# Attention block: softmax totals and the high halves of short units move to ScalarE, the engines' static orders are drawn up anew, and row chunks leave the head

### What is the reference?

```python
def attn(x):                                   # x: layernorm of the input, (1, 2048, 256)
    q = rms_norm((x @ Wq).reshape(1, 2048, 16, 128), gq)
    k = rms_norm((x @ Wk).reshape(1, 2048, 4, 128), gk)
    v = (x @ Wv).reshape(1, 2048, 4, 128)
    k, v = repeat(k, 4, axis=2), repeat(v, 4, axis=2)
    s = einsum('bqhd,bkhd->bhqk', q, k) * 128 ** -0.5
    s = where(causal, s, -inf)
    return einsum('bhqk,bkhd->bqhd', softmax(s), v).reshape(1, 2048, 2048) @ Wo

def ffn(x):
    return ((silu(x @ gate_w.T * gate_s) * (x @ up_w.T * up_s)) @ down_w.T) * down_s

x = x + attn(layernorm(x))
x = x + ffn(layernorm(x))
```

### What was edited?

ScalarE takes the totals: one operation for a beat of one score slot, two (`part`, `total`) for a beat of two. ScalarE also takes the high half of `p` in units of up to eight key tiles; longer units keep it on GpSimd. The scheduler's ranks become places in one sequence of beats (`place_of` with `AHEAD`), and it no longer starts certain VectorE and GpSimd steps (`PORT`) at the same time. Of the four row chunks of the head the later three are given places among the beats (`ROWS_DUE`), and their buffers lie elsewhere. The weights, the feed-forward weights and the second norm get places in the same sequence.

```diff
+PORT = {"dve": ("lo", "w_lo", "row_lo", "row_lo2", "norm", "norm2", "ff_lo", "ff_lo16", "gains"),
+        "pool": ("hi", "k_gain", "k_lo")}
+AHEAD = dict(score=5, max=1.5, exp=-9, bias=3, part=0.5, total=8, inverse=12, hi=-17, lo=-6, turn=4, q=10,
+             q_squares=11.5, q_hi=14, q_lo=8, q_scale=19, turn_q=18.5, pv=-15.5, out_hi=-4, out_lo=5.5, wo=5, x_add=-9)
+ROWS_DUE = (-100, 9, 13, 24)
...
+def hi_on_act(u):
+    return unit_tiles(u) <= 8
...
+def uses_port(step, engine):
+    return step[0] in PORT.get(engine, ())
+def place_of(step):
+    b = step[1] if step[0] in OF_HEAD else GH * step[1]
+    return b - AHEAD[step[0]]
...
         def opens(step):
+            if uses_port(step, self.engine[step]):
+                return max(start_at[step], port_free - 0.12)
...
+            if uses_port(step, name):
+                port_free = clock[name]
...
-        add("dve", ("stats", c), 1.7, 0, [("load_x", c)])
+        due = ROWS_DUE[c]
+        add("dve", ("stats", c), 1.7, due, [("load_x", c), late("stats", c, 1), (None, ("w_lo", 0, W_Q), ("row_lo", 1), ("row_lo", 2))[c]])
...
-            add("pool", ("total", b), 0.29 if len(slots) == 1 else 0.67, 0, [("exp", b, len(slots) - 1), late("inverse", b, SMALL), late("total", b, 1)])
+            if len(slots) == 2:
+                add("act", ("part", b), 0.2, None, [("exp", b, 0), late("inverse", b, SMALL)], 0.2)
+            add("act", ("total", b), 0.2, None, [("exp", b, len(slots) - 1), late("inverse", b, SMALL), late("total", b, 1),
+                                                 ("part", b) if len(slots) == 2 else None], 0.2)
...
-            add("pool", ("hi", b), 0.24 + 0.1075 * n, 1, [("inverse", b), late("hi", b, 1),
+            add("act" if hi_on_act(u) else "pool", ("hi", b), 0.24 + 0.1075 * n, None, [("inverse", b), late("hi", b, 1),
...
-                elif kind == "total":
-                    nc.gpsimd.tensor_scalar(total[:, a:a + 1], sums[:, a, 0:1], sums[:, a, 1:2], 2.0 ** -14,
-                                                ALU.add, ALU.mult).then_inc(total_done, 1)
...
+                elif kind == "part":
+                    nc.scalar.activation(part_sum[:, a:a + 1], sums[:, a, 0:1], ACT.Copy, scale=2.0 ** -14).then_inc(part_ready, 1)
+                elif kind == "total":
+                    act.wait_ge(pair_free[bank], count)
+                    if final:
+                        act.wait_ge(part_ready, parts_done(b + 1))
+                        nc.scalar.activation(total[:, a:a + 1], sums[:, a, 1:2], ACT.Identity, bias=part_sum[:, a:a + 1],
+                                             scale=2.0 ** -14).then_inc(total_done, 1)
+                    else:
+                        nc.scalar.activation(total[:, a:a + 1], sums[:, a, 0:1], ACT.Copy, scale=2.0 ** -14).then_inc(total_done, 1)
+                elif kind == "hi":
+                    act.wait_ge(inv_done, b + 1)
...
+                    nc.scalar.activation(p16[:, at:at + n], src, ACT.Copy, scale=inv[:, b % SMALL:b % SMALL + 1]).then_inc(p_hi_act, 1)
...
-                    dve.wait_ge(p_hi, b + 1)
+                    dve.wait_ge(p_hi_act if hi_on_act(b // GH) else p_hi, his_done(b + 1))
```

More of the change, by code:

```diff
@@ L55 @@
 W_COLS = ((W_K, W_V), (W_QQ,), (W_OO,), (W_HID, W_DOWN))
+PORT = {"dve": ("lo", "w_lo", "row_lo", "row_lo2", "norm", "norm2", "ff_lo", "ff_lo16", "gains"),
[3 more added lines that the diff above has]
+ROWS_DUE = (-100, 9, 13, 24)
+FF_DUE = (2, 18, 22)
+WEIGHTS_AHEAD = 59
+KV_AHEAD = 0
+NORM2_AFTER = 21
+OF_HEAD = ("score", "max", "exp", "bias", "part", "total", "inverse", "hi", "lo", "turn")
 LAG = dict(pe=0.22, dve=0.14, act=0.16, pool=0.1, sp=0.12)
@@ L74, in slots_done, with parts_done, his_done @@
     return sum(GH * len(score_slots(v)) for v in range(u)) + h * len(score_slots(u))
+def parts_done(b):
+    return sum(1 for c in range(b) if len(score_slots(c // GH)) == 2)
+def hi_on_act(u):
+    return unit_tiles(u) <= 8
+def his_done(b):
+    return sum(1 for c in range(b) if hi_on_act(c // GH) == hi_on_act((b - 1) // GH))
 def heads_at_once(u):
@@ L102, with cleared_by @@
 P_SPOT = ring_places(lambda b: 2 * unit_tiles(b // GH) * P, PRING, lambda b: heads_at_once(b // GH))
+def cleared_by(b):
+    return max((P_SPOT[c][1] for c in range(b + 1) if P_SPOT[c][1] is not None), default=None)
 def last_of_turn(b):
@@ L128, in add @@
     def add(self, engine, step, cost, rank, after=(), lag=None):
-        self.engine[step], self.cost[step], self.rank[step], self.lag[step] = engine, cost, rank, LAG[engine] if lag is None else lag
+        self.engine[step], self.cost[step], self.lag[step] = engine, cost, LAG[engine] if lag is None else lag
+        self.rank[step] = place_of(step) if rank is None else rank
         self.after[step] = [s for s in after if s is not None]
@@ L219, in make_plan @@
-    for g in range(GROUPS):
[L220 to L231, removed]
+        due = ROWS_DUE[c]
@@ new lines, in make_plan @@
+        add("sp", ("turn_rows", c), turned(16), due - 1, [("row_lo", c), late("turn_rows", c, 1)], 2.2)
+    add("dve", ("gains",), 1.4, -90, [("w_lo", 0, W_KV)])
+    for g in range(GROUPS):
+        for part, cost in ((W_KV, 0.75), (W_Q, 1.1), (W_O, 1.1)):
+            if g:
+                free = ("row_lo", NCH - 1) if (g, part) == (1, W_KV) else ("w_lo", g - (part == W_KV), (part - 1) % 3)
+                clear = (("kv", NCH * g - 1), ("q", NT * g - 1), ("wo", NT * g - 1))[part]
+                due = GH * NT * g - WEIGHTS_AHEAD + part
+            else:
+                free, clear, due = None, None, (-99, -97, -16)[part]
+            add("sp", ("load_w", g, part), 1.0, due if g else (-195, -180, -160)[part], [free], 4.0 + ((3.0, 5.0, 6.0)[part] if g == 0 else 0))
+            add("dve", ("w_max", g, part), cost + 0.35, due, [("load_w", g, part), ("v_lo", 0) if (g, part) == (0, W_O) else None])
+            add("pe", ("w_turn", g, part), 0.15, due - 3, [("w_max", g, part)])
+            add("dve", ("w_one", g, part), 0.45, due - 2, [("w_turn", g, part)])
+            add("pe", ("w_spread", g, part), 0.1, due - 3, [("w_one", g, part)])
+            add("dve", ("w_all", g, part), 0.15, due - 2, [("w_spread", g, part)])
+            add("dve", ("w_scale", g, part), 0.5, due - 1, [("w_all", g, part)])
+            add("act", ("w_hi", g, part), cost + 0.1, due, [("w_scale", g, part), clear])
+            add("dve", ("w_lo", g, part), cost + 0.1, due, [("w_hi", g, part)])
@@ L235, in make_plan @@
         due = max(0, NT * g + TPC * (c % NCH) - 3)
+        place = GH * due - KV_AHEAD if c else -50
         old = (c - KRING) // NCH if c >= KRING else None
-        add("pe", ("kv", c), 2.65, 0, [("w_lo", g, W_KV), ("turn_rows", c) if g == 0 else None,
+        add("pe", ("kv", c), 2.65, place, [("w_lo", g, W_KV), ("turn_rows", c) if g == 0 else None,
                                        ("score", GH * due, 0) if c else None, late("kv", c, 1)])
[L239 to L247, removed]
+        add("act", ("k_squares", c), 1.05, place, [("kv", c), late("k_root", c, 1)])
+        add("act", ("v_hi", c), 0.5, place, [("kv", c), ("pv", NT * ((c - VRING) // NCH + 1) - 1, NT - 1) if c >= VRING else None])
+        add("pool", ("k_root", c), 1.4, place, [("k_squares", c)])
+        add("act", ("k_norm", c), 1.1, place, [("k_root", c), late("k_lo", c, 1)])
+        add("dve", ("v_lo", c), 0.6, place, [("v_hi", c), ("k_norm", c)])
+        add("pool", ("k_gain", c), 1.28, place, [("k_norm", c), ("gains",)])
+        add("act", ("k_hi", c), 0.5, place, [("k_gain", c), late("turn_k", c, 1)])
+        add("pool", ("k_lo", c), 1.17, place, [("k_hi", c)])
+        add("sp", ("turn_k", c), turned(8), place, [("k_lo", c),
                                                 ("score", GH * NT * (old + 1) - 1, 1) if old is not None else None], 2.2)
@@ L251, in make_plan @@
         g, i, n = u // NT, u % NT, unit_tiles(u)
-        add("pe", ("q", u), 1.3, -1, [("w_lo", g, W_Q), ("turn_rows", i // TPC) if g == 0 else None, late("q", u, 1),
+        add("pe", ("q", u), 1.3, None, [("w_lo", g, W_Q), ("turn_rows", i // TPC) if g == 0 else None, late("q", u, 1),
                                       ("score", GH * (u - 3) + GH - 1, len(score_slots(u - 3)) - 1) if u >= 3 else None])
[L254 to L258, removed]
+        add("act", ("q_squares", u), 1.1, None, [("q", u), late("q_scale", u, SCALES)])
+        add("act", ("q_hi", u), 0.5, None, [("q", u), ("q_squares", u), late("turn_q", u, 2), ("q_lo", u - 1) if u else None])
+        add("dve", ("q_lo", u), 0.6, None, [("q_hi", u), late("q_lo", u, 1)])
+        add("pool", ("q_scale", u), 1.8, None, [("q_squares", u), ("gains",), late("q_scale", u, 1), ("k_lo", 0)])
+        add("sp", ("turn_q", u), turned(8), None, [("q_lo", u)], 2.2)
         slots = score_slots(u)
@@ L267, in make_plan @@
-                add("act", ("exp", b, s), 0.235 + 0.000835 * w, 1,
```

(82 more changed lines are left out.)

102 lines of the change are left out of this document (43 added, 59 removed).

### What does the profiler show before the change?

How to read it: one execution, slowest core, us unless ns; L and a number is a source line. 1 busy time by engine, 2 the same in 40 slices (tenths; PEclk the granted TensorE clock), 3 DMA queues, 4 the chain that set the end, 5 groups by cost and what they waited for, 6 DMA issues and landing times.

```text
span 1233.2 us, 18481 instructions
## 1 busy us (share of the span) xinstructions
PE 1068.1 (87%) x5946; PEld 548.5 (44%) x5946; DVE 1018.8 (83%) x1764; ACT 629.5 (51%) x1723; POOL 677.4 (55%) x802
## 2 busy tenths in 40 slices
PE   1578889989888899998988999888989889899997
PEld 1244444444444444544444544345544444444554
DVE  7799898887878899887888997888787998984646
ACT  2676555554664455555654555456655454442332
POOL 2476666655854665666845665548666665450000
PEclk9799999999999999999999999999999999999999
DMA  7699999989838999999359999899379999995101
GB/s 171 123 200 182 195 189 164 189 153 171 130 66 158 199 190 176 176 177 182 64 112 187 189 172 182 156 183 171 57 144 197 181 189 189 180 177 98 27 18 35
DMA packets 690512, 187.94 MB, mean 152 GB/s; under 512 B 677488, under 2 KB 687600, under 8 KB 690416
## 3 DMA queue, kind: packets, MB, share of 16 engines
q1 hardware_dynamic: 688512, 186.50, 82.5%
q10 hardware_dynamic: 1904, 0.27, 0.2%
HBM read 12.13 MB, written 4.46 MB: 13 GB/s over the span
## 4 chain that ended last, share of the span: by engine, by line
PE 31%; DVE 26%; POOL 15%; issue 13%; DMA 10%; ACT 4%; SPq 1%; POOLq 0%; ACTq 0%; DVEq 0%
PE pair L1278 9%; DVE neg_max L1040 9%; DMA pT<-p 8%; DVE p L1066 8%; POOL p L758 6%; PE outT L1171 3%; PE outT L1173 3%; PE outT L1172 3%; PE pair L1171 2%; POOL q_root L729 2%; PE pair L1173 2%; PE pair L1172 2%; POOL total L743 2%; PE misc L1171 2%; PE misc L1173 2%
## 5 line engine op out<-in xcount | busy, mean ns | idle before, releaser
L862 ACT ACTIVATE e<-pair,bias,q_scale 128x1024 f32<-128x1024 f32 (+7 forms) x384 | 366.1, 957 | 355.5 <-DVE bias L1050 252.9
L1278 PE MATMUL pair<-kT,qT 128*128 128x512 f16 (+3 forms) x1920 | 419.2, 350 | 71.2 <-ACT e L862 50.0
L1066 DVE SCALAR_TENSOR_TENSOR p<-e,inv,p 128x128 f16<-128x128 f32 (+15 forms) x256 | 365.2, 1429 | 55.3 <-POOL p L758 54.7
L758 POOL TENSOR_SCALAR p<-e,inv 128x128 f16<-128x128 f32 (+15 forms) x256 | 318.6, 1247 | 152.4 <-DMA pT<-p 80.4
L1040 DVE TENSOR_REDUCE neg_max<-pair 128x1 f32<-128x1024 f32 (+7 forms) x384 | 342.2, 902 | 40.2 <-PE pair L1278 39.1
L1278 PEld LDWEIGHTS pair<-kT,qT 128*128 128x128 f16 x1920 | 168.3, 98 | 256.1 <-ACT e L862 99.2
L1171 PE MATMUL outT<-pT,v 128*128 128x512 f16 x544 | 206.2, 379 | 11.8 <-DMA pT<-p 6.8
L1173 PE MATMUL outT<-pT,v 128*128 128x512 f16 x544 | 206.1, 379 | 0.0
L1172 PE MATMUL outT<-pT,v 128*128 128x512 f16 x544 | 206.1, 379 | 0.0
L743 POOL TENSOR_SCALAR total<-sums 128x1 f32<-128x1 f32 x128 | 97.5, 762 | 146.8 <-ACT e L862 141.5
L1171 PE MATMUL misc<-w,out 128*128 128x256 f16 x256 | 70.7, 276 | 23.4 <-DVE out L1072 17.8
(11 more groups left out here) (157 smaller groups left out, 1467.6 us busy)
## 6 DMA issues: line engine op xcount, KB each, us to landing
pT<-p SPq DMA_TRANSPOSE x232, 5.2
kept_ff<-pT SPq DMA_DIRECT2D x6, 384.0 KB, 2.9
x<-in_L_attn_x_dram SPq DMA_DIRECT2D x4, 512.0 KB, 8.5
out_dram<-x SPq DMA_DIRECT2D x16, 128.0 KB, 1.8
w_raw<-in_L_attn_Wq_dram SPq DMA_DIRECT2D x3, 512.0 KB, 3.8
w_raw<-in_L_attn_Wo_dram SPq DMA_DIRECT2D x3, 512.0 KB, 4.4
qT<-q SPq DMA_TRANSPOSE x64, 3.4
w<-kept_ff SPq DMA_DIRECT2D x1, 768.0 KB, 4.7
```

Of the source, the lines that this page charges most:

```text
L758: nc.gpsimd.tensor_scalar(p16[:, at:at + n], src, inv[:, b % SMALL:b % SMALL + 1], 1.0, ALU.mult, ALU.mult).then_inc(p_hi, 1)
L862: nc.scalar.activation(e[:, at + start:at + start + width], pair_bank[bank][:, 0:width], ACT.Exp, bias=bias[:, a:a + 1], scale=q_scale[:, ...
L1066: nc.vector.scalar_tensor_tensor(out=p16[:, at + n:at + 2 * n], in0=e[:, E_SPOT[b][0]:E_SPOT[b][0] + n], scalar=inv[:, b % SMALL:b % SMALL ...
L1278: last = nc.tensor.matmul(pair_bank[bank][:, a:a + w], qT[:, u % QRING, GH * q_part + h, :], keys, start=(q_part, k_part) == (0, 0), stop= ...
```

### How fast was the old version?

| | |
|---|---|
| median of three runs | 1235.93 us |
| profiled execution | 1234.99 us, span 1233.2 us |
| TensorE busy | 1068.1 us, 87% |
| VectorE busy | 1018.8 us, 83% |
| ScalarE busy | 629.5 us, 51% |
| GpSimd busy | 677.4 us, 55% |
| DMA, main queue | 186.50 MB, 82.5% of 16 engines' span |

### What was predicted before the run?

No single engine was taken to bound the attention body; the order in which the static queues meet costs the rest. The sum was 1236 - 13 (VectorE) - 20 (totals and orders) - 7 (head) = 1196 us, range 1158 to 1236.

### Faster or slower?

The kernel now needs 5.5% less time.

The change makes the kernel faster: 1168.09 us, the median of four runs (1166.1 to 1170.28), against 1236.32 us before in the same rounds; the ratio is 0.9453, interval 0.9429 to 0.9477. That is 68.2 us less, and inside the predicted range.

A forecast was written before the change was run, and what follows sets the result against it.

The forecast's parts named there:

- VectorE's contention: VectorE's low halves in short units lose their overlap with GpSimd: 0.2 us on 128, 26 us, half reaching the end, 13 us.
- shorter totals and orders together: Shorter totals and orders avoiding overlaps fill perhaps 20 of the 71 us for which TensorE waits ahead of the scores.
- 7 us for the head: Two of four row chunks leave the head, some 4 us of VectorE each; most returns later, 7 us taken.
- The forecast's 762 ns: The total, a 762 ns GpSimd operation between the exponential and the reciprocal, shrinks to about 0.2 us.
- The opposite case: ScalarE, in order: high halves waiting for the reciprocal hold back exponentials, 0.2 us on half of 384; near 1255 us; slower 0.11.

### Why was the prediction right, and where its sum was not?

The main cause of the 68.2 us is that the new orders and the relief of GpSimd work together and leave TensorE idle less: 103.8 us instead of 165.1 in spans of 1166.8 and 1233.2 us. With the new orders alone the kernel took 1220.4 us, with the moves to ScalarE alone 1225.0, with both 1168.1. Alone they bring 14.6 and 10.1 us of 1235.0 in those rounds; some 43 us come only with both. In the profiled runs TensorE's idle time fell by 23.8 us with the orders alone, 15.4 with the moves alone and 61.3 with both. The rest of what comes only with both is TensorE's busy time on the same matmuls: 1077.3 and 1070.8 us with one half, at a granted clock of 0.975 and 0.980, against 1063.0 with both, at 0.985 (1068.1 before, at 0.986). Whether the idle stretches brought the clock down was not shown.

- *Direction and range.* The forecast was 1196 us in 1158 to 1236, faster; measured 1168.1. The sum took 40 us off where 68 went. The range is wide: 1220.4 and 1225.0 us, the times of either half alone, lie in it as well, so it does not speak for the mechanism.
- *The step that failed* is that the parts were priced one by one and added: 13 us for VectorE's contention, 20 us for shorter totals and orders together, 7 us for the head. The second term is the one that was mis-sized. It was bounded by TensorE's 71.2 us of idle time ahead of the scores, of which it took 20; these fell to 36.8, by 34.4, and TensorE's whole idle time by 61.3 us. The other 27 us lay in waits that the forecast did not name: those ahead of the query and output projections went from 32.5 to 22.1 us, ahead of the weights' scales from 27.0 to 17.2, ahead of keys, values and feed-forward from 16.7 to 9.3. Ahead of the products with the values the idle time did not fall (11.8 to 12.7 us). Nor did the forecast price what each half does for the other.
- *What the orders give.* They tie each stage to a fixed distance in beats from the others, so that scores run ahead by a set stock. With the products with the values put 50 beats behind a unit's first beat in place of 15.5, and all else of the change kept, the kernel took 1209.9 us, 42 more, and TensorE waited 36.1 us instead of 15.3 for the low halves of outputs. Before the change, the last long unit of a group waited for the scores of several short ones: 36.1 to 39.5 us from the unit before it, against 23.7 to 25.3 after, and the DMA share, whose transposes wait for those products, was 0.36 to 0.43 instead of 0.59 to 0.68. The place alone is not enough: with it approximated by a rank under the old orders the time stayed at 1238.7 us (1225.6 with the moves), and with the products ahead of the scores everywhere, under the old orders, it rose to 1420.9.
- *What the moves give.* Under the new orders, putting the totals on ScalarE is worth 33.9 us (1220.4 to 1186.6) and the short units' high halves 18.5 more (to 1168.1). With a spare operation on GpSimd in each total's place half of the totals' worth was lost again (1203.5 us). So half comes of GpSimd being free of them. The remaining half is consistent with the total coming sooner (a GpSimd total that starts while VectorE runs a low half takes 0.91 us on average, others 0.25), but the kernel with the spare operations and the one with the totals on GpSimd also differ by 11.4 us in TensorE's busy time, at granted clocks of 0.988 and 0.975, so this half stays open. The forecast's 762 ns, for a total of two score slots, was a mean of 72 that start during a low half, 1.11 us each, and 56 others, 0.31 us; ScalarE's 206 to 295 ns were forecast as about 200.
- *VectorE's contention* was forecast as 26 us of low halves in the short units, half of them on the path. These low halves fell by 12.1 us (sum over the eight shapes, 117.8 to 105.7), less than half, so 13 us would need all of it to reach the end, which no run shows.
- *Keeping VectorE and GpSimd steps apart* was part of the 20 us term. Without it the kernel took 1194.8 us, 27 more, though its low halves were only 5.7 us longer in all; TensorE's wait for score banks grew from 27.1 to 46.5 us. So it counts mostly through the orders that it leads to, not through faster instructions; why those orders are better was not taken apart further.
- *The head.* 7 us were forecast for row chunks leaving it. TensorE did 10.4 instead of 5.1 us of work in the first 35 us and the first output left 4.3 us earlier (58.1 against 62.4), but at unit 11 only 1.7 us of the lead were left (239.5 against 241.2). The new head was not run alone.
- *The opposite case* was that ScalarE's queue, in order, would hold exponentials back, to 1255 us. ScalarE went from 629.5 to 776.2 us busy (forecast about 800) and GpSimd from 677.4 to 431.2 (forecast near 450), and TensorE's wait ahead of the scores for exponentials fell from 50.0 to 27.1 us. Even with the moves under the old orders the time was 1225.0 us, not above the kernel before.

What stays open: an edit redraws all orders, so 42, 27 and 18 us are what each piece is worth in this set of places, and they do not add up to the whole. A set of places found anew for each variant might give other shares, and some of each share may be the luck of one drawing, since no run redrew the orders without a change that should matter. The change also alters cost estimates of the scheduler and gives places to the weights, the feed-forward weights and the second norm; none of these was taken apart.

### What carries over to other kernels?

In this kernel, where four engines run fixed orders and were 51 to 87% busy, the relief of one engine brought 10 us, new orders 15 and both 68. So with static orders try both together before either is thrown away. Place the stages by their distance along one sequence rather than by a priority per kind; here a rank either put the products off at the end of each group or, with the products first, lengthened the wait for score banks (1420.9 us). Judge a local gain at a later common point: 70 us won at the group ends were lost one stretch further on. And compare TensorE's busy time as well as its idle time between variants: on the same matmuls it ran from 1060.8 to 1128.1 us here, the longest at the lowest granted clock (0.936).

### What did the hardware show unexpectedly?

A GpSimd total of two score slots, an operation that writes a single column, took up to 2.30 us (median 0.43) where its successor on ScalarE took 0.28 to 0.35 us; nearly half of GpSimd's totals started during a VectorE low half with two SBUF inputs and took 0.91 us on average, against 0.25 us for the rest. A tiny operation on GpSimd in a latency chain can cost as much as the large VectorE instruction beside it: 1.52 us next to 1.54 in one pair of the trace.
